# Gate products of two blocks in one, with the experts' weights interleaved in strips of 64 columns

**Profile.** How to read it: one execution, slowest core, us unless ns; L and a number is a source line. 1 busy time by engine, 2 the same in 40 slices (tenths; PEclk the granted TensorE clock), 3 DMA queues, 4 the chain that set the end, 5 groups by cost and what they waited for, 6 DMA issues and landing times.

```text
span 1190.3 us, 30540 instructions
## 1 busy us (share of the span) xinstructions
PE 955.8 (80%) x8800; PEld 721.0 (61%) x8800; DVE 735.7 (62%) x2514; ACT 779.5 (65%) x2408; POOL 705.9 (59%) x884
## 2 busy tenths in 40 slices
PE   6999999999999999999999649767766745866600
PEld 5777777777776777777776437545544533534400
DVE  4578888888887888888888437424343423423623
ACT  6888888888887888888887528564545543544500
POOL 3237767776776677667767450545555564555575
PEclk9999999999999999999999669797666676666755
DMA  8626634444441221222123438564545543544421
GB/s 268 278 111 242 241 136 176 172 167 167 176 161 64 67 94 64 93 66 95 66 91 136 129 118 274 167 185 145 159 134 149 170 134 119 175 125 148 140 62 48
DMA packets 75993, 169.99 MB, mean 143 GB/s; under 512 B 13856, under 2 KB 24416, under 8 KB 75936
## 3 DMA queue, kind: packets, MB, share of 16 engines
q1 hardware_dynamic: 57248, 133.63, 32.0%
q0 software_dynamic: 16384, 33.59, 10.1%
q10 hardware_dynamic: 2304, 2.10, 0.5%
HBM read 66.50 MB, written 102.76 MB: 142 GB/s over the span
## 4 chain that ended last, share of the span: by engine, by line
PE 62%; issue 11%; another core or an unknown queue 8%; ACT 6%; POOL 5%; DVE 5%; ACTq 1%; DMA 0%; DVEq 0%; POOLq 0%
PE psS L454 10%; PE psO L532 10%; PE psY L445 7%; PE psT L482 7%; PE psS L643 5%; PE psT L631 4%; PE psVM L445 4%; PE psA L494 4%; POOL yg L990 4%; PE psY L654 2%; PE psO L654 2%; ACT w_b L834 2%; ACT p_sb L758 1%; PE psT L616 1%
## 5 line engine op out<-in xcount | busy, mean ns | idle before, releaser
L990 POOL DMA_INDIRECT yg<-block_y,pos_u x256 | 248.0, 969 | 229.9 <-issue 61.2
L963 POOL DMA_INDIRECT slot_x<-xn_src,slot_u x240 | 244.8, 1020 | 99.4 <-issue 53.5
L758 ACT ACTIVATE p_sb<-psS,negmax 128x256 f32<-128x256 f32 x512 | 236.0, 473 | 86.4 <-DVE negmax L1314 80.4
L1355 DVE COPY w_b<-w_all 128x192 f32 x497 | 98.5, 264 | 220.9 <-remote 182.4
L925 POOL TENSOR_SCALAR p_sb<-p_sb,rinv 128x256 f32<-128x256 f32 x256 | 142.9, 566 | 119.0 <-DVE rinv L1263 115.5
L1314 DVE TENSOR_REDUCE negmax<-psS 128x2 f32<-128x512 f32 x256 | 164.1, 682 | 32.6 <-PE psS L454 31.3
L321 ACT COPY pT_sb<-psT 128x512 f32<-128x512 f32 x256 | 140.6, 612 | 13.2 <-PE psT L482 12.2
L454 PE MATMUL psS<-qk_sb 64*128 64x256 f32 x1024 | 146.8, 406 | 2.0 <-ACT p_sb L758 2.0
L532 PE MATMUL psO<-pT_sb,v_sb 128*64 128x256 f32 x1024 | 138.8, 391 | 5.2 <-issue 3.5
L643 PE MATMUL psS<-xbT,w_b 128*64 128x64 f32 x1664 | 101.8, 269 | 41.4 <-issue 31.1
L482 PE MATMUL psT<-ident,p_sb 128*128 128x128 f32 x1024 | 132.8, 273 | 2.3 <-POOL p_sb L925 2.3
(11 more groups left out here) (181 smaller groups left out, 1987.1 us busy)
## 6 DMA issues: line engine op xcount, KB each, us to landing
block_y<-zero SPq DMA_DIRECT2D x26, 1024.0 KB
xb<-slot_x SPq DMA_DIRECT2D x104, 256.0 KB
block_y<-y_b SPq DMA_DIRECT2D x96, 256.0 KB
slot_x<-zero SPq DMA_DIRECT2D x15, 1024.0 KB
w_all<-in_wgd_dram SPq DMA_DIRECT2D x16, 960.0 KB
slot_x<-zero SPq DMA_DIRECT2D x1, 11264.0 KB, 40.9
yg<-block_y,pos_u POOLq DMA_INDIRECT x256
slot_x<-xn_src,slot_u POOLq DMA_INDIRECT x240
```

The costliest lines, as they stand in the source:

```text
L758: act.activation(p_sb[:, (g - 1) % 2, h, qt, :], psS[:, h, qt * SEQ:(qt + 1) * SEQ], ACT.Exp, bias=negmax[:, (g - 1) % 2, h, qt:qt + 1], s ...
L963: pool.indirect_dma_start(slot_x, bass.IndirectOffsetOnAxis(ap=slot_u[:, int(last), i, j:j + 1], axis=0), (xn2 if last else xn2_src)[:, i, ...
L990: pool.indirect_dma_start(yg[:, r, k, :], None, block_y, bass.IndirectOffsetOnAxis(ap=pos_u[:, n, k:k + 1], axis=0)).then_inc(gat_last if ...
```

**Starting point.**

| What | us |
|---|---|
| Median of 3 runs | 1191.86 (1191.18 to 1196.58) |
| The profiled execution's own time | 1192.24 |
| Its span | 1190.3 |
| PE busy over the span | 955.8 |
| ACT busy / DVE busy / POOL busy | 779.5 / 735.7 / 705.9 |
| PE busy in 900 to 925 us, clock 0.64 of full | 18.95 of 25 |
| PE busy in 725 to 750 us, clock 1.00 of full | 22.13 of 25 |
| Start of the chain's unbroken row of gathers | 1121.04 |

**Reference program.**

```python
logits = x @ router_w.T + expert_bias[None, :]
probs = jax.nn.sigmoid(logits)
top_w, top_idx = jax.lax.top_k(probs, TOP_K)          # TOP_K = 8 of 160
...
h1 = jax.nn.silu(jnp.einsum('th,eih->eti', x, w_gate)) # H = 128, INTER = 64
h1w = h1 * combine.T[:, :, None]
routed = jnp.einsum('eti,ehi->th', h1w, w_down)
shared = jax.nn.silu(x @ w_gate_shared.T) @ w_down_shared.T
```

**Patch.** From group 28 on blocks i and i+2 share one gate product: 128 weight columns (two experts) by 128 rows, so that half of the result, the rows of one block with the weights of the other, is not used. The ring of weights is laid out so that the gate weights of a pair lie side by side, and the down weights of the two alternate in strips of 64 columns. Silu reads the two used quarters in two instructions, one for each half of the partitions. GpSimd waits at every fourth gather in place of every third; the count of groups it waits for still rises by one for three gathers.

```diff
@@ -54,7 +54,9 @@
 STORE_LAG = 6
 WIDE_FROM, WIDE_TO = 2 * RING, (E + SEQ_BLK) // GB
 STATE_AT = 4 * E
-PACE, PACE_HEAD, PACE_FROM = 3, 27, 33
+PACE, PACE_PER, PACE_HEAD, PACE_FROM = 4, 3, 27, 33
+JOINT_FROM = 28
+JOINT = (0, 1, 4, 5)
 NGRP = NBLK // GB
 CLEAR = NBLK * HB // 1024
 CLEAR_A = 22
@@ -229,7 +231,7 @@
         xbT = sb("xbT", [D, 2, RW, P])
         h_b = sb("h_b", [P, 2, GB // 2, HB])
         y_b = sb("y_b", [P, 2, RW, D])
-        w_b = sb("w_b", [P, RING, GB, INTER + D])
+        w_b = sb("w_b", [P, RING, GB // 2, 1 + D // INTER, 2, INTER])
         xb = sb("xb", [P, RING, RW, D])
         blk_i = sb("blk_i", [P, NBLK], I32)
         w_all = sb("w_all", [P, E, INTER + D])
@@ -277,6 +279,22 @@
         def is_wide(n):
 
             return WIDE_FROM <= n < WIDE_TO
+
+        def pair_of(i):
+
+            return i % 2 + 2 * (i // 4), i // 2 % 2
+
+        def weights_at(r, i):
+
+            c, h = pair_of(i)
+            return w_b[:, RING - 1 - r, c, :, h, :]
+
+        def weights_from(e):
+            return w_all[:, bass.ds(e, 1), :].rearrange("p o (k i) -> p (o k) i", i=INTER)
+
+        def is_joint(n, share):
+
+            return n >= JOINT_FROM if isinstance(n, int) else share
 
         def y_at(r, wide):
 
@@ -618,6 +636,7 @@
 
 
             hidden = h_b[:].rearrange("p a k t -> p a (k t)")
+            rows_of = xbT[:].rearrange("p a k (i t) -> p a i k t", i=GB)
 
             def hidden_place(i):
                 c = i % 2 + 2 * (i // 4)
@@ -638,9 +657,15 @@
                 if share and copied_by_dve(n) < GB:
                     pe.wait_ge(s["wa_cp"], act_copies(n) + 1)
                 wait(pe, s["h_ok"], n - 1)
-                for i in TILES:
+                for i in JOINT if is_joint(n, share) else ():
+
+                    c, _ = pair_of(i)
+                    m = pe.matmul(psS[:, par, c * 2 * HB:(c + 1) * 2 * HB],
+                                  w_b[:, RING - 1 - r, c, 0].rearrange("p h i -> p (h i)"),
+                                  rows_of[:, par, i:i + 3:2], start=True, stop=True)
+                for i in () if is_joint(n, share) else TILES:
                     half, cols = hidden_place(i)
-                    m = pe.matmul(psS[half, par, cols], w_b[:, RING - 1 - r, i, 0:INTER],
+                    m = pe.matmul(psS[half, par, cols], weights_at(r, i)[:, 0],
                                   xbT[:, par, :, i * P // GB:(i + 1) * P // GB], start=True, stop=True)
                 m.then_inc(s["g_ps"], 1)
 
@@ -652,7 +677,7 @@
                 for i in TILES:
                     half, cols = hidden_place(i)
                     m = pe.matmul(ps[i // 2 % 2][i % 2 * HB:(i % 2 + 1) * HB, 0, i // 4 * D:(i // 4 + 1) * D],
-                                  hidden[half, par, cols], w_b[half, RING - 1 - r, i, INTER:], start=True, stop=True)
+                                  hidden[half, par, cols], weights_at(r, i)[half, 1:], start=True, stop=True)
                 m.then_inc(s["y_ps"], 1)
 
             def experts(it, chunk=None, share=True):
@@ -796,12 +821,18 @@
                 wait(act, s["g_ps"], n - 1)
                 act.copy(xbT[:, par].rearrange("p a t -> p (a t)"), psT[:, par, :]).then_inc(s["xt2_ok"], 1)
 
-            def silu(r, n):
+            def silu(r, n, share=True):
                 par = r % 2
                 act.wait_ge(s["g_ps"], n + 1)
                 wait(act, s["y_ps"], n - 1)
-                act.activation(h_b[:, par].rearrange("p k t -> p (k t)"), psS[:, par, 0:GB // 2 * HB],
-                               ACT.Silu).then_inc(s["h_ok"], 1)
+                for h in range(2) if is_joint(n, share) else ():
+
+                    half = slice(h * INTER, (h + 1) * INTER)
+                    m = act.activation(h_b[half, par], psS[half, par, :].rearrange("p (k h t) -> p k h t", h=2, t=HB)[:, :, h, :],
+                                       ACT.Silu)
+                if not is_joint(n, share):
+                    m = act.activation(h_b[:, par].rearrange("p k t -> p (k t)"), psS[:, par, 0:GB // 2 * HB], ACT.Silu)
+                m.then_inc(s["h_ok"], 1)
 
             def stored(r, n, back):
 
@@ -831,7 +862,7 @@
 
                 first = copied_by_dve(n)
                 for i, e in enumerate(experts_of(act, n, first, GB - first), first):
-                    m = act.copy(w_b[:, RING - 1 - r, i, :], w_all[:, bass.ds(e, 1), :].rearrange("p o i -> p (o i)"))
+                    m = act.copy(weights_at(r, i), weights_from(e))
                 m.then_inc(s["wa_cp"], 1)
 
             def experts(it, chunk=None, share=True, wide=False):
@@ -851,7 +882,7 @@
                         keep_input(B)
                         weights_of(2, 2)
                         exponentials(B)
-                    silu((r - 1) % RING, n - 1)
+                    silu((r - 1) % RING, n - 1, share)
                     if r == 0 and chunk is not None:
                         shared(chunk)
                     if early == 1:
@@ -986,7 +1017,7 @@
 
                     i = TOPK * n + k
                     if i % PACE == 0:
-                        pool.wait_ge(s["xt2_ps"], min(PACE_HEAD + i // 2, PACE_FROM + i // PACE, NGRP))
+                        pool.wait_ge(s["xt2_ps"], min(PACE_HEAD + i // 2, PACE_FROM + i // PACE_PER, NGRP))
                     pool.indirect_dma_start(yg[:, r, k, :], None, block_y,
                                             bass.IndirectOffsetOnAxis(ap=pos_u[:, n, k:k + 1], axis=0)
                                             ).then_inc(gat_last if n == NT - 1 and k == TOPK - 1 else gat[r], 16)
@@ -1352,7 +1383,7 @@
                 if not first:
                     dve.wait_ge(s["y_ps"], n - RING + 1)
                 for i, e in enumerate(chosen_experts):
-                    m = dve.tensor_copy(w_b[:, RING - 1 - r, i, :], w_all[:, bass.ds(e, 1), :].rearrange("p o i -> p (o i)"))
+                    m = dve.tensor_copy(weights_at(r, i), weights_from(e))
                 m.then_inc(s["w_cp"], 1)
 
             def combine(n, q, r):
```

**Predicted.** From group 28 on the TensorE-ScalarE ping-pong, mostly TensorE, was taken to bound the kernel. The sum was 1191.9 - 35 + 15 + 5 = 1177 us, 8 times in 10 between 1145 and 1216 us.

**Outcome.** New time over old: 1.0192, so slower.

The changed kernel takes 1214.73 us (median of 10 runs, 1208.38 to 1225.04) beside 1191.52 us of the kernel before: 1.0192 times as long, 95% interval 1.0157 to 1.0226. The profiled execution has a span of 1216.1 us, 26 us more than the one of before.

A forecast was written before the change was run, and what follows sets the result against it.

The forecast's parts named there:

- GpSimd's new pacing: At the end: it hardly moves it; the last 48 gathers begin behind a VectorE combination and keep their 70 us.
- starved of instructions: TensorE from group 28 on: instructions arrive too slowly within gate products, some 7 to 9 us in a turn of 21.
- Halving the gate instructions: From group 28 on: 8 of 16 gate instructions and their weight loads leave each group, saving some 35 us over 17 turns.
- columns that no longer run side by side: Gate products on TensorE: array halves stop working side by side; a quarter of 0.8 us over 76 groups, 15 us, counts.
- Silu in two instructions: ScalarE: two instructions of about 0.38 us for one of 390 ns, 28 us mostly in idle time; 5 us count.
- The way named as strongest for a slower kernel: Count-independent gaps; doubled columns and second Silu fully on the chain for a third of groups: 30 us, 1222 us.

**Why the prediction was wrong.**

- GpSimd's new pacing, a wait at every fourth gather in place of every third, was forecast to hardly move the end, since the last 48 gathers begin behind a combination on VectorE and not behind the paced wait. It stood in the sum with nothing. That is the step that failed, and the pacing is the main cause of the slower kernel. With the wait moved to every fourth gather and nothing else, the kernel before took 1223.23 us beside 1184.74 us, 1.0345 times as long; with the old pacing put back alone the changed kernel took 1183.15 us, 1.0001 times as long. The last 48 gathers do begin behind a combination, but that one comes 25.6 us later: its time is decided by the whole stretch in which groups and gathers run side by side, and the pacing changes that stretch. GpSimd's waits for a freed tile grew from 50.2 to 95.9 us in the changed kernel, and the last group's down products start at 1151.6 us and not at 1124.9.
- TensorE was said to be starved of instructions once a turn of four groups, from gaps of 1.11 and 0.50 us in gate products that wait for nothing, and the starved time to shrink with the count of instructions. The gaps are real, and they did shrink: the idle time ahead of gate products for which the profile has no cause was 9.2 us in 55 groups before, and 2.2 us in 53 groups with the joint product and the old pacing. They were taken too large: all idle time of TensorE for which the profile has no cause was 59 us in these 55 groups, 4.3 us a turn, where 7 to 9 were assumed. And what they coincide with was missed. The gap of 1.11 us at 910.88 us lies in a row of gathers that GpSimd had begun at 907.71 us; from 690 to 704 us of the kernel before, with 12 indirect transfers from GpSimd and in code without a loop, TensorE recorded 20 instructions, and 247 in the 14 us from 709 us on, without any transfer from GpSimd. The Trainium skill says under "Instruction fetch mechanics" of its page "Runtime: NRT & Kernel Launch" that a taken branch whose target is out of the current window forces a fetch; the 14 us above show a starvation without any branch, and no run here shows one from a branch.
- Halving the gate instructions was forecast to give 35 us, less 15 us for columns that no longer run side by side: 20 us net. The lengths came as forecast, 1.92 us a group at the lower clock (1.9 forecast) beside 1.12. The net worth, reckoned from the other parts by subtraction, is 1.35% or 16 us, give or take 5, so this term holds as far as it can be told. "TensorEngine Tiling (Array Packing)" of the Trainium skill allows two column tiles for at most 64 stationary columns ("When to Use Tiling"); the trace agrees, since 16 instructions of 64 columns by 64 rows took 1.12 us and 8 of 128 columns by 128 rows, as many rows in all, 1.92 us.
- Silu in two instructions was put at 5 us. Alone it took 1.0066 times as long, 8 us (5 to 11 by the interval); about a third of its 28 us of ScalarE counted, not a sixth.
- The new place of the weights was left out of the sum. VectorE's copy into strips takes 343 to 345 ns where it took 253 (medians), and the strips alone make the kernel 1.0070 times as long, 8 us. By the Trainium skill, "VectorE: DVE Perf Modes" under "What auto-detection actually checks", the two-port mode wants source and destination with outermost dimensions that are both even or equal. If the source counts as one run of 192 against three strips, that fits the 90 ns; another width of strip was not tried.
- The way named as strongest for a slower kernel, doubled columns and the second Silu in full on the path for a third of the groups, gave a time near the measured one (1222 us) by a mechanism that does not hold: with both in place and the old pacing the kernel was as fast as before. That the number came near is luck.

Without the pacing, then, some 16 us of gain for the product and twice 8 us of cost for the strips and for Silu cancel: 1.0001. The product's 16 us were reckoned from this balance and do not confirm it. The pacing on top makes 1.0192 of it, about 23 us, where it alone on the kernel before made 1.0345; why it costs less with the joint product was not looked into.

Why fewer waits cost so much is shown in part. The count of unbroken rows of eight and more gathers, 7 in the kernel before, rose to 17 in the changed kernel and to 19 with the pacing alone. Waiting at every third gather for a count one group lower, an earlier start with the old pattern, gave 1.0244, so an earlier start costs by itself. Waiting at every fourth gather for a count one group higher, by which no gather may start earlier than before, gave 1.0145, so the earlier start is not all of it. Whether the rest comes from the length of a row, from its place at the borders of a tile, or from the gathers that wait longer by the higher count stays open.

**What to carry to other kernels.**

Look at what the other engines do while GpSimd issues indirect transfers one behind the other: here the same 256 gathers with fewer waits between them made the kernel 1.0345 times as long. A wait that looks like lost time on an engine with room may be the time in which the others work; try it by itself before it goes into a larger change. When several parts go in together, run each alone: here a gain of some 16 us (if the parts add up) lay under two costs of 8 us and one of over 20.

**What the runs showed of the hardware that was not expected.**

- In a long unbroken row of indirect DMA issues on GpSimd (16 scatters, 684.94 to 704.87 us of the kernel before) TensorE started one instruction of a group's gate products per 1.4 us, with the DMA engines busy by 0.15 and 20 instructions recorded in 14 us, beside 247 in the 14 us from 709 us on. Its records slow down 5 us behind the start of the row and recover 3 us behind its end. Whether GpSimd holds it up, and by which path, is open.
- In such rows records of TensorE and what others see of it lie far apart: in the kernel before with the wait at every fourth gather alone, the gate products are recorded as ended at 989.88 us (988.76 + 1.12), and the Silu that waits for them starts at 998.50 us, after ScalarE sat idle for 7.29 us. Which of the two is late, the record or the semaphore, the trace does not say.
- A copy of 192 float32 on VectorE went from 253 to 343 ns (medians) with a destination in three strips of 64; the same copy on ScalarE went from 353 to 357 ns.
